# Convolution by 128-column products for two shifts of the input, 64-column pairs for the other two, and the residual carried in the centre tap

**Trace summary.** One profiled execution on the slowest core, in us unless ns is written; L12 is line 12 of the kernel. 1 busy time (PEld: TensorE's weight loads), 2 busy tenths in 40 slices (PEclk: granted clock), 3 DMA queues, 4 the chain that ended last, 5 costly groups with the idle time before them and its releaser, 6 DMA issues. The chain is left out here.

```text
span 1325.2 us, 30064 instructions; the slowest of 8 cores (1322.8 to 1325.2 us)
## 1 busy us (share of the span) xinstructions
PE 1211.0 (91%) x11194; PEld 540.0 (41%) x11194; DVE 978.5 (74%) x2061; ACT 907.8 (69%) x1947; POOL 848.6 (64%) x515
## 2 busy tenths in 40 slices
PE   2589999999999999999999999999999987569998
PEld 1234444444444444444444444444444432224443
DVE  5367888888888888888888888888888775226665
ACT  3337877777777777777777777777777764225554
POOL 5126787878787878787878787878787866440000
PEclk9779999999999999999999999999999997579999
DMA  5554444444444444444444444444444210010000
GB/s 148 79 175 120 120 119 120 120 120 120 120 120 120 120 120 120 119 122 120 119 124 120 122 121 120 119 120 122 117 127 119 70 36 1 1 25 26 26 26 25
DMA packets 61400, 132.77 MB, mean 100 GB/s; under 512 B 21624, under 2 KB 41480, under 8 KB 61256
## 3 DMA queue, kind: packets, MB, share of 16 engines
q1 hardware_dynamic: 61256, 130.86, 36.0%
HBM read 80.47 MB, written 16.07 MB: 73 GB/s over the span
## 5 line engine op out<-in xcount | busy, mean ns | idle before, releaser
L405 POOL TENSOR_TENSOR sums<-sums,probs 128x1568 f32<-128x1568 f32 x128 | 457.1, 3571 | 70.6 <-ACT probs L740 61.3
L740 ACT ACTIVATE probs<-bank 128x392 f32<-128x392 f32 x768 | 346.2, 494 | 99.9 <-PE bank L878 89.4
L532 DVE TENSOR_REDUCE part_max<-bank 128x1 f32<-128x448 f32 x672 | 366.0, 615 | 14.2 <-PE bank L857 14.2
L878 PE MATMUL bank<-qs,ks 98*128 98x392 f16 x768 | 224.2, 340 | 8.5 <-DMA qs<-row_parts 4.7
L857 PE MATMUL bank<-ks,qs 96*128 96x448 f16 x672 | 204.8, 359 | 1.7 <-DVE part_max L532 1.2
L818 PE MATMUL bank<-parts,conv_centred 128*64 128x392 f16 x1728 | 185.9, 346 | 3.0 <-DVE xn L475 2.1
L373 POOL TENSOR_TENSOR xh<-xh,mask 128x112 f32<-128x112 f32 x128 | 48.0, 396 | 190.9 <-ACT xh L659 190.9
L893 PE MATMUL bank<-probs,vs 128*32 128x392 f32 x1536 | 161.7, 516 | 2.8 <-ACT probs L740 1.6
L878 PEld LDWEIGHTS bank<-qs,ks 98*128 98x128 f16 x768 | 64.5, 97 | 168.5 <-ACT probs L740 95.2
L1126 ACT ACTIVATE h<-l_bank,parameters 128x392 f32<-128x392 f32 x128 | 79.8, 674 | 75.8 <-PE l_bank L1187 75.8
L381 POOL TENSOR_TENSOR low<-xh,high 128x1008 f16<-128x1008 f32 x64 | 128.7, 2034 | 4.5 <-ACT high L666 1.6
(11 more groups left out here) (181 smaller groups left out, 2047.3 us busy)
## 6 DMA issues: line engine op xcount, KB each, us to landing
xh<-in_x_halo_dram SPq DMA_DIRECT2D x32, 1008.0 KB, 9.6
xr<-in_x_own_dram SPq DMA_DIRECT2D x32, 784.0 KB, 7.7
ks<-key_dram SPq DMA_DIRECT2D x96, 196.0 KB, 3.5
parts<-high SPq DMA_DIRECT2D x64, 261.0 KB, 3.8
parts<-low SPq DMA_DIRECT2D x64, 261.0 KB, 4.9
key_dram<-key_parts SPq DMA_DIRECT2D x128, 98.0 KB, 2.3
qs<-row_parts SPq DMA_DIRECT2D x256, 0.2 KB
out_dram<-fin SPq DMA_DIRECT2D x16, 196.0 KB, 1.9
```

The source lines that it names most:

```text
L405: gp.tensor_tensor(sums[:, par, :], sums[:, par, :], group_of(n, g), ALU.add).then_inc(sum_done, 1)
L532: v.tensor_reduce(part_max[:, b, m:m + 1], x_bank[use.bank][:, 0:MW], AX.X, ALU.max).then_inc(x_freed[use.bank], 1)
L740: s.activation(probs_of(n, k), s_bank[g % SB][rows, 0:T], ACT.Exp, scale=scale).then_inc(p_ready, 1)
L878: done = mm(into[:, 0:T], ks[par][0:KS + 2, key_at(k):key_at(k) + P], queries, start=True, stop=True)
```

**Timings so far.**

| | before |
|---|---|
| time, median of 3 runs (lowest to highest) | 1336.92 us (1334.67 to 1430.18) |
| profiled execution, its own time / span of its slowest core | 1327.0 us / 1325.2 us |
| spans of the 8 cores | 1322.8 to 1325.2 us |
| granted TensorE clock, mean of each core | 0.960 to 0.964 |
| PE busy / PEld busy | 1211.0 us (91%) / 540.0 us (41%) |
| DVE / ACT / POOL busy | 978.5 us (74%) / 907.8 us (69%) / 848.6 us (64%) |
| instructions on PE | 11194 products, 11194 weight loads |
| conv products, centred and sign weights | 1728 and 576 |
| products with the centring matrix | 384 records, 80.1 us busy |

**Computes.**

```python
x = x + _L0_conv_ref(_gn(x), L0_conv_weight)      # 3x3, 64 -> 64 channels, weights are signs
t = _to_tokens(x)                                 # 3136 tokens of 64 channels an image
t = t + _L1_attn_ref(_ln_t(t), W_q, W_k, W_v, W_o, b_o)   # one head of 32 over all tokens
t = t + _L1_ffn_ref(_ln_t(t), ...)                # 8 experts, gated per token place
x = _from_tokens(t, x)
```

**Patch.** The four input columns that a pair of output columns (even, odd) needs are called shifts 0 to 3. Shifts 1 and 2 serve both output columns: they are now one product of 128 columns each, whose weights are two neighbouring taps (the taps are stored in reverse order for it). Shifts 0 and 3 serve one output column each and stay a pair of 64-column products. A piece thus has 6 products of 128 columns and 3 pairs, for 9 pairs before.

The float32 products with the centring matrix are gone. In pieces 1 to 3 the centre tap is, for each image, the centred tap plus centring times the group's deviation (the raw image is the normalized one times deviation plus mean). That sum is rounded to float16, and a further pair of 64-column float16 products adds what the rounding left out. VectorE computes these taps in a new step of three instructions on 128x64, saves the reciprocal of the scale and the centred mean, and adds the mean when it reads the bank. A further product of one column in the group norm's step gives that mean. The load of the raw image waits for an earlier image's piece. The second layer norm's two tiles become one. All places in AT are new numbers.

```diff
-        return [(p, dy) for p in range(PIECES) for dy in range(3)]
+        return [(p, part) for p in range(PIECES) for part in range(3)]
...
+WIDE_TAPS = ((0, 1), (0, 2), (2, 1)), ((2, 2), (1, 1), (1, 2))
...
-        block, pair = sb("block", [P, P]), sb("pair", [P, P])
+        block, pair = sb("block", [P, P]), sb("pair", [P, 2, P])
...
-        tap_mean, centring = sb("tap_mean", [P, TAPS]), sb("centring", [P, P])
+        tap_mean, centring = sb("tap_mean", [P, TAPS]), sb("centring", [P, C])
+        centre_row, centre_low = sb("centre_row", [P, 2, 3, C], F16), sb("centre_low", [P, 2, C], F16)
+        tap_whole, deviation, centred_mean = sb("tap_whole", [P, C]), sb("deviation", [P, 2]), sb("centred_mean", [P, 2])
...
-        sq2, rstd2 = sb("sq2", [P, T]), sb("rstd2", [P, T])
+        sq2 = sb("sq2", [P, T])
+        rstd2 = sq2
...
-                    wait(sp, residual_ready, PIECES * (n - 1))
+                    wait(sp, residual_ready, PIECES * (n - 2) + 1)
...
+                            v.tensor_copy(centred_mean[:, par:par + 1], x_bank[use.bank][:, 2:3]).then_inc(means_saved, 1)
...
+                            v.reciprocal(deviation[:, par:par + 1], gs[:]).then_inc(deviation_ready, 1)
...
+                        elif kind == "taps":
+
+                            wait(dve, conv_done, PIECES * (n - 1))
+                            if n == 0:
+                                dve.wait_ge(weights_ready, TAPS)
+                                dve.wait_ge(centring_ready, 1)
+                            dve.wait_ge(deviation_ready, n + 1)
+                            v.scalar_tensor_tensor(tap_whole[:], centring[:], deviation[:, par:par + 1], conv_centred[:, TAPS // 2, :], ALU.mult, ALU.add).then_inc(tap_chain, 1)
+                            v.scalar_tensor_tensor(centre_row[:, par, 1, :], centring[:], deviation[:, par:par + 1], conv_centred[:, TAPS // 2, :], ALU.mult, ALU.add).then_inc(tap_chain, 1)
+                            dve.wait_ge(tap_chain, 2 * n + 2)
+                            v.tensor_tensor(centre_low[:, par, :], tap_whole[:], centre_row[:, par, 1, :], ALU.subtract).then_inc(taps_ready, 1)
...
-                                v.tensor_copy(piece(xn, p), c_bank[:, 0:T]).then_inc(residual_ready, 1)
+                                if p == 1:
+                                    dve.wait_ge(means_saved, n + 1)
+                                v.tensor_scalar(piece(xn, p), c_bank[:, 0:T], centred_mean[:, par:par + 1], None, ALU.add).then_inc(residual_ready, 1)
...
+                    place = tap // 3 * 3 + 2 - tap % 3
...
+                    if tap in (3, 5):
+                        for j in range(2):
+                            v.tensor_scalar(centre_row[:, j, 5 - tap, :], turned, mean, None, ALU.subtract)
+                    v.tensor_scalar(conv_centred[:, place, :], turned, mean, None, ALU.subtract).then_inc(weights_ready, 1)
...
+                            wait(act, x2_ready, n // 2)
...
-                            mm(bank[:, 0:2], pair[:], mv2[:], start=True, stop=True).then_inc(x_filled[use.bank], 1)
+                            mm(bank[:, 0:2], pair[:, 0, :], mv2[:], start=True, stop=True)
+                            mm(bank[:, 2:3], pair[:, 1, :], mv2[:, 0:1], start=True, stop=True).then_inc(x_filled[use.bank], 1)
                         elif kind == "conv":
 
-                            p, dy = a
+                            p, part = a
                             chunks = parts[:, 2 * p * HALO:2 * (p + 1) * HALO, :].rearrange("p (m r) w -> p m r w", m=2)
-                            if dy == 0:
+                            if part == 0:
                                 pe.wait_ge(parts_loaded, 4 * 16 * (n + 1))
                                 wait(pe, residual_ready, PIECES * n + p)
-                            weights = conv_centred if p else conv_st
-                            for dx in range(3):
-                                for j in range(2):
-                                    into = c_bank[j * C:(j + 1) * C, 0:T].rearrange("p (m r w) -> p m r w", m=2, w=QUADS)
-                                    done = mm(into, weights[:, dy * 3 + dx, :], chunks[:, :, dy:dy + CR, column(j + dx)],
-                                              start=dy + dx == 0, stop=p == 0 and dy + dx == 4)
-                            if dy == 2:
+                            taps = conv_centred if p else conv_st
+                            if part < 2:
+                                for dy, shift in WIDE_TAPS[part]:
+                                    row = taps[:, 3 * dy:3 * dy + 3, :]
+                                    if p and dy == 1:
+                                        pe.wait_ge(taps_ready, n + 1)
+                                        row = centre_row[:, par, :, :]
+                                    into = c_bank[:, 0:T].rearrange("p (m r w) -> p m r w", m=2, w=QUADS)
+                                    mm(into, row[:, 2 - shift:4 - shift, :].rearrange("p t o -> p (t o)"), chunks[:, :, dy:dy + CR, column(shift)],
+                                       start=(dy, shift) == WIDE_TAPS[0][0], stop=False)
+                            else:
+                                narrow = [(dy, taps[:, 3 * dy + 2, :], 0, taps[:, 3 * dy, :], 3) for dy in range(3)]
                                 if p:
-
-                                    for j in range(2):
-                                        done = mm(c_bank[j * C:(j + 1) * C, 0:T], centring[:, j * C:(j + 1) * C], piece(xr[:, par, :], p), start=False, stop=True)
+                                    narrow.append((1, centre_low[:, par, :], 1, centre_low[:, par, :], 2))
+                                for place, (dy, even, even_shift, odd, odd_shift) in enumerate(narrow):
+                                    for j, weights, shift in ((0, even, even_shift), (1, odd, odd_shift)):
+                                        into = c_bank[j * C:(j + 1) * C, 0:T].rearrange("p (m r w) -> p m r w", m=2, w=QUADS)
+                                        done = mm(into, weights, chunks[:, :, dy:dy + CR, column(shift)], start=False, stop=place == len(narrow) - 1)
...
-    return {"ident": ident, "block": block, "pair": pair}
+    return {"ident": ident, "block": block, "pair": np.concatenate([pair, pair @ (ident - block)], axis=1)}
```

More of the change, by code:

```diff
@@ L61 @@
 AT = {
[L62 to L124, removed]
+    "load": (-3.9262,),
+    "stats": (-3.4107, -3.2740, -3.2683, -3.2479),
+    "moments": (-3.1909,),
+    "pair": (-3.1308,),
@@ new lines @@
+    "root": (-3.0640,),
+    "taps": (-2.1372,),
+    "shift": (-2.9915,),
+    "norm": (-3.0244, -2.9696),
+    "mask": (-2.8477, -2.8421),
+    "high": (-2.9618, -2.9476),
+    "low": (-2.7476, -2.7096),
+    "part_move": (-2.5913,),
+    "conv": (-2.1588, -2.1525, -2.1403, -2.0599, -2.0577, -1.9538, -1.8969, -1.8951, -1.8882, -1.8507, -1.8305, -1.7569),
+    "residual": (-2.0837, -1.8903, -1.8640, -1.4902),
+    "mean": (-1.9157,),
+    "centre": (-1.8196,),
+    "square": (-1.8407, -1.6158, -1.5761, -1.3068),
@@ new lines @@
+    "var_own": (-1.6892,),
+    "var_k": (-1.2225, -1.2090),
+    "var_v": (-1.1647, -1.1635),
+    "rstd_own": (-1.6743,),
+    "rstd_k": (-1.2721, -1.2448),
+    "rstd_v": (-1.1301, -1.1157),
+    "own": (-1.4794,),
+    "base": (-0.9184,),
+    "query": (-1.2517,),
+    "query_high": (-1.2942,),
+    "query_low": (-1.2845,),
+    "key": (-1.1750, -1.1747),
+    "key_scale": (-1.2117, -1.1937),
+    "key_high": (-1.2425, -1.1367),
+    "key_low": (-1.0901, -1.0871),
+    "key_move": (-0.9406,),
@@ new lines @@
+    "value": (-1.1028, -1.0937),
+    "value_scale": (-1.0349, -0.8648),
+    "value_turn": (-0.0589,),
+    "max": (-0.7971, -0.7926, -0.7807, -0.7775, -0.7563, -0.7394, -0.7095, -0.6721, -0.5983, -0.5967, -0.5405, -0.5172, -0.4505, -0.4386,
+         -0.4127, -0.3977, -0.3651, -0.3376, -0.3032, -0.2988, -0.2556),
+    "top": (-0.7686, -0.7632, -0.7553, -0.7535, -0.7417, -0.7213, -0.6695, -0.6605, -0.6475, -0.6434, -0.6301, -0.6129, -0.6093, -0.5948,
+         -0.5432, -0.5304, -0.5260, -0.5233, -0.5199, -0.4900, -0.4458),
@@ new lines @@
+    "max_rest": (-0.6870,),
+    "top_rest": (-0.6619,),
+    "max_turn": (-0.2491,),
+    "top_turn": (-0.4326,),
+    "row_max": (-0.4214,),
+    "row_part": (-0.2933,),
+    "row_rest": (-0.1133,),
+    "row": (0.0084,),
+    "score": (-0.0066, 0.0096, 0.0712, 0.0951, 0.1391, 0.1404, 0.1520, 0.1592, 0.1912, 0.1970, 0.2243, 0.2375, 0.2626, 0.3000, 0.3771, 0.3950,
+         0.4810, 0.5533, 0.5757, 0.5960, 0.6445, 0.6632, 0.7113, 0.7264, 0.7637),
+    "exp": (0.0063, 0.0291, 0.0407, 0.0593, 0.0784, 0.0984, 0.1136, 0.1138, 0.1170, 0.1407, 0.2018, 0.2626, 0.2907, 0.3147, 0.3471, 0.3493,
+         0.3650, 0.5134, 0.5148, 0.5580, 0.5983, 0.6280, 0.6642, 0.8635, 0.9224),
@@ L125 @@
+    "sum": (0.3306, 0.3379, 0.5300, 0.6572, 1.1318),
+    "fold": (1.0148,),
+    "attend": (0.4624, 0.5949, 0.7764, 0.8175, 0.8411, 0.8881, 0.9131),
```

(25 more changed lines are left out.)

**After the run.** The kernel now needs 2.3% more time.

The changed kernel took 1365.9 us (median of 4 runs, 1363.22 to 1370.33) beside 1336.87 us for the kernel before: a ratio of 1.0226, 95% interval 1.0185 to 1.0267.

The account below looks back on a forecast made before the run. TensorE's fixed product order was taken to bound the kernel at 33.6 us an image; 1.8 plus about 0.1 less 0.3 saves about 1.6 us, 51 us over 32 images, 47 taken: 1335 - 47 = 1288 us, range 1268 to 1322.

Parts of the forecast that it names:

- at 33.88 of 42 us it has room for an estimated 0.6 us: VectorE, steady stretch: busy 33.88 of 42 us, so five small instructions and a bank read with addition fit, estimated 0.6 us.
- TensorE's fixed order of products sets it: Steady stretch: TensorE, busy 40.43 of 42 us, sets the period of 33.6 us per image.
- the 33.6 us counted from the score products: Steady-stretch period per image, from 30 score products in 42 us, 24 to an image.
- The float32 products are the gain: Centring on TensorE: float16 pair at 0.18 us replaces four float32 records of 0.78 us; 3 x 0.60 = 1.8 us an image.
- 1.6 us an image on TensorE: Net TensorE saving: centring 1.8 us, 128-column products about 0.1 us, less 0.3 us for the group norm's one-column product.
- the step with the added one-column product: Group norm on TensorE: two more short records, estimated to give back 0.3 us an image.
- The six 128-column products: Convolution pieces on TensorE: 0.175 us each against 0.179 us a pair; 24 per image gain about 0.1 us.
- The rival of the prediction: Waits through ACT and DVE set the period; new DVE steps add 0.6 us an image, about 1355 us; no own chance.

**Why the prediction was wrong.**

The prediction was 1288 us, 1268 to 1322, for a measured 1365.9 us, 2.3% slower.

**The main cause.** In 28 of the 32 images, a VectorE instruction that reads two tensors from SBUF starts inside GpSimd's 3.5 us sum, which also reads SBUF, and finishes only when the sum has: 3.9 us in place of 0.56 us. Letting the sum wait until VectorE's two key subtractions are done, and nothing else, took the changed kernel from a ratio of 1.023 to 0.970 of the kernel before and the distance between images from 33.69 to 31.26 us. In the kernel before it is 32.79 us. Moving those subtractions into the sum in the kernel before made that one 2.2% slower. Moving the three new instructions behind them left the changed kernel 2.2% slower, as the first of the three was then held for 3.56 us in place of 0.28 us. The same wait in the kernel before, where nothing was held, made it 0.8% slower.

The Trainium skill, "SBUF — State Buffer", section "SBUF: two separate sides", states this as a rule: a VectorE instruction with two SBUF inputs and a GpSimd instruction that reads SBUF take the shared port pair for their whole length, whichever starts first, and the other blocks. By that rule, the traces agree: in all three kernels with a held instruction it ends 0.1 to 0.4 us after the sum.

**The step that failed** is "at 33.88 of 42 us it has room for an estimated 0.6 us", said of VectorE. Room was counted as a share of busy time. What mattered was where in the image the new instructions stand, and what GpSimd does then. They read two SBUF tensors each and pushed the key subtractions, which do so too, past the start of the sum; the margin in the kernel before was about 0.2 us. The estimate left out 3.3 us of holding in nearly every image. Even without it the 0.6 us was low: with the sum waiting, VectorE was busy 1024.6 us for 978.5 before, 1.44 us an image. Of this 0.5 us is another small meeting (`gb`, one element a partition, at a mean of 0.63 us for 0.14), and about 0.9 us is new work.

**"TensorE's fixed order of products sets it".** This held for the kernel before and again when the sum waited (40.43 and 40.94 of 42 us busy). It did not hold in the changed kernel, where VectorE had 39.75 us and TensorE 39.57 us. Subtracting TensorE's waits for other engines (as the profile lists them, us 264 to 990) from the distance between images leaves the time that TensorE takes for itself:

| kernel | distance, us | TensorE waits, us an image | rest, us |
|---|---|---|---|
| before | 32.79 | 0.74 | 32.05 |
| before, subtractions moved into the sum | 33.88 | 1.82 | 32.06 |
| before, the sum waits | 33.06 | 1.02 | 32.04 |
| changed | 33.69 | 2.77 | 30.92 |
| changed, the three new instructions behind the subtractions | 33.63 | 2.66 | 30.97 |
| changed, the sum waits | 31.26 | 0.31 | 30.95 |
| changed, places of the kernel before | 33.07 | 2.04 | 31.03 |

The new arithmetic takes 1.0 to 1.1 us an image from TensorE in every order; all other differences are waits. In the changed kernel these grew by 2.03 us, more than the saving. (An image took 32.79 us, not the 33.6 us counted from the score products; the forecast does not hang on it.)

**The float32 products are the gain: the mechanism was right, the size too large.** The forecast was 1.6 us an image on TensorE. With the sum waiting, one centred piece runs like this on TensorE:

```profile
611.70 0.90 PE L856 MATMUL bank<-parts,conv_centred 128*128 128x392 f16 x4
612.44 0.53 PE L856 MATMUL bank<-parts,centre_row 128*128 128x392 f16 x2
612.90 0.69 PE L865 MATMUL bank<-parts,conv_centred 128*64 128x392 f16 x6
613.43 0.35 PE L865 MATMUL bank<-parts,centre_low 128*64 128x392 f16 x2
613.61 0.50 PE L945 MATMUL bank<-osb,wo_st 128*64 128x196 f32 x4
```

It takes 611.70 to 613.61, 1.91 us, where the kernel before took 2.39 us (665.46 to 667.85): 0.48 us saved, three times, 1.44 us. Piece 0, which has no such products, takes 0.10 us longer (1.83 for 1.73 us), and the step with the added one-column product 0.21 us longer (0.53 for 0.32 us). That leaves 1.1 us of the forecast 1.6 us, as in the table. The six 128-column products take 1.20 us (611.70 to 612.90), 0.20 us each, where the forecast had 0.175; the pairs of 64 columns keep 0.178 us (0.71 us for four). So the 128-column form cost a little, and did not save.

**The period still fell by 1.53 us without the meeting**, close to the 1.6 us forecast, which is luck: 1.1 us are TensorE's products, and 0.4 us are waits of the kernel before that the new places took away. The new arithmetic in the old order of the work gained nothing (33.07 us an image, ratio 1.006), since TensorE's waits grew by 1.3 us there. The forecast took it for granted that a saving on the busiest engine comes out in any order. Which of the new places take the waits away was not tried; putting the old arithmetic on the new places gave 1624.8 us, because its raw image cannot be loaded that early.

**The rival of the prediction** (waits through VectorE set the period, 1355 us) had the direction and nearly the time, but not by its cause: it priced 0.6 us of new work an image and no held instruction. The period did grow, by 0.90 us, although the holding is 3.3 us. With the sum waiting it fell by 1.53 us, so 2.43 us of the 3.3 us showed.

**The second phase** took a further part on some cores. Of the 36.2 us between the two spans, 22.6 us lie between the first and the last image's `t<-att` record, 4.6 us ahead of them and 9.0 us behind. On core 2 the second-layer-out products of the experts run from 1208.6 to 1357.3, 148.7 us, on core 7 from 1205.3 to 1345.8, 140.5 us, in the kernel before 139.7 us. From 1205 to 1320 core 2 was granted 0.85 of full speed; the kernel before had 1.00 there, with the same instructions in that phase. Cores 0 to 3 show it, cores 4 to 7 do not, and the spans of these are 1349.9 to 1358.1 us, still 2.0 to 2.5% above those of the kernel before. Executions of the kernel before differ in their clock too (lowest mean of a core 0.939 at 1342.2 us, 0.960 at 1327.0 us). Why it came is open.

**What to carry to other kernels.**

Before adding to VectorE, ask which of its instructions read two SBUF tensors, and what GpSimd runs at that moment. Here a 0.28 us instruction that landed in a 3.5 us sum took 3.56 us, whatever room the shares of busy time had left. A maximum far above the median of one shape (3914 ns for 560) was the sign in the trace. It can be mended by order: let the long GpSimd instruction wait for the short ones, if its result is not urgent, and try the wait against the kernel's own order, as it cost 0.8% where nothing met. A cheaper form on the busiest engine did not pay here until the work around it was ordered anew, since the saving turned into waits for VectorE. To see which of the two happened, subtract the busiest engine's waits from the period.

**What was not expected of the hardware.**

- An instruction of one element a partition is held as well: `gb`, 0.14 us alone, had a mean of 0.63 us where the sum ran late.
- The sum is lengthened too when it starts inside a subtraction: 3.86 us in the changed kernel and 3.67 us in the kernel before, for 3.52 and 3.53 us where it waited for them.
- Two 64-column float16 products side by side cost no more than one of 128 columns: 0.178 us a pair for 0.20 us, over 392 columns.
- The hold is uneven in cost: 3.3 us cost 2.43 us where VectorE was busy 90% without it (37.87 of 42 us), and 3.1 us cost 1.09 us where it was busy 81% (33.88 of 42 us). That the share is the reason is not shown.
- A short idle stretch of TensorE can be followed by the lower clock: with the subtractions moved into the sum, 4 of the 28 waits of 1.8 us were followed by 3.4 us at 1.2 GHz, and that image took 1.2 us more.
